# A convolutional scan kernel: two intermediates of the first layer move from SBUF to PSUM, and one gate eviction moves up in ScalarE's order

## What was changed

nT and T2 lose their places in `tmp` and are written to the two banks of pD, which delta's product has left by then; all that read them read pD. TensorE's next product into pD (`delta(u + 1)`) now waits for step "e4", the last reader of T2, in place of `g_done`. VectorE's wait for `g_done` stands ahead of nT in place of ahead of v. ScalarE evicts the second gate half of the unit ahead inside `first_squares`, after the two squares of nt and before the squares of d and D, in place of after all four. GpSimd's product p waits for its own "d" of the unit before.

```diff
@@ -536,7 +536,7 @@
         s_done = {n: sem(f"s_{n}") for n in S_OPS}
         block = ctx.enter_context(nc.Block())
 
-        NAMES = "p nt0 nt1 d0 d1 nT D E T2 e4 c1M c2M c1N c2N pN1 pN2 alpha beta".split()
+        NAMES = "p nt0 nt1 d0 d1 D E e4 c1M c2M c1N c2N pN1 pN2 alpha beta".split()
         tmp = sb("tmp", [P, len(NAMES), HALF])
 
         def t(name):
@@ -676,7 +676,7 @@
                     after(pe, out_done, 2 * (u - 1))
                     sums(u - 1)
                 if u + 1 < UNITS:
-                    pe.wait_ge(g_done, u + 1)
+                    pe.wait_ge(v_done, vn(u, "e4"))
                     delta(u + 1)
                 if u + 2 < UNITS:
                     pe.wait_ge(xn_done, u + 3)
@@ -739,6 +739,8 @@
                 act.wait_ge(p_done, pn(u, "nt"))
                 square("tt", pZ[:, 0, :], nt)
                 square("st", pZ[:, 1, :], nt, scale=-1.0, bias=s["half"][:, :])
+                if u + 1 < UNITS:
+                    gate(u + 1, 1)
                 act.wait_ge(p_done, pn(u, "d"))
                 square("D", t("D"), d)
                 act.wait_ge(s_done["D"], u + 1)
@@ -746,11 +748,11 @@
 
             def later_squares(u):
                 act.wait_ge(v_done, vn(u, "nT"))
-                square("TT", pZ[:, 0, :], t("nT"))
+                square("TT", pZ[:, 0, :], pD[:, 0, :])
                 act.wait_ge(v_done, vn(u, "c2M"))
-                square("sT", pZ[:, 1, :], t("nT"), scale=-1.0, bias=s["half"][:, :])
+                square("sT", pZ[:, 1, :], pD[:, 0, :], scale=-1.0, bias=s["half"][:, :])
                 act.wait_ge(v_done, vn(u, "T2"))
-                square("sq", pZ[:, 0, :], t("T2"), bias=s["half"][:, :])
+                square("sq", pZ[:, 0, :], pD[:, 1, :], bias=s["half"][:, :])
 
             normalise(0)
             normalise(1)
@@ -760,7 +762,6 @@
             softplus(0)
             gate(1, 0)
             first_squares(0)
-            gate(1, 1)
             for u in range(UNITS):
                 later_squares(u)
                 if u + 2 < UNITS:
@@ -775,8 +776,6 @@
                     gate(u + 2, 0)
                 if u + 1 < UNITS:
                     first_squares(u + 1)
-                if u + 2 < UNITS:
-                    gate(u + 2, 1)
             take(UNITS - 1)
 
         @block.vector
@@ -815,25 +814,25 @@
                 X = flat(pX[:, :, :])
                 v.wait_ge(p_done, pn(u, "d"))
                 v.wait_ge(s_done["tt"], u + 1)
-                step("nT", lambda: tsc(t("nT"), d, 2.0, K0, ALU.mult, ALU.subtract))
+                v.wait_ge(g_done, u + 1)
+                step("nT", lambda: tsc(pD[:, 0, :], d, 2.0, K0, ALU.mult, ALU.subtract))
                 v.wait_ge(s_done["st"], u + 1)
                 step("c2M", lambda: tsc(t("c2M"), K1, -0.25, d, ALU.add, ALU.subtract))
                 step("c1M", lambda: tsc(t("c1M"), nt, -1.0, d, ALU.add, ALU.mult))
                 v.wait_ge(bx_done, u + 1)
-                v.wait_ge(g_done, u + 1)
                 step("v", lambda: tts(X, gg[:, :], X, ALU.mult))
                 v.wait_ge(s_done["TT"], u + 1)
                 v.wait_ge(s_done["D"], u + 1)
-                step("T2", lambda: tsc(t("T2"), t("D"), -2.0, K0, ALU.mult, ALU.add))
+                step("T2", lambda: tsc(pD[:, 1, :], t("D"), -2.0, K0, ALU.mult, ALU.add))
                 v.wait_ge(s_done["sT"], u + 1)
                 step("c2N", lambda: tsc(t("c2N"), K1, -0.25, t("D"), ALU.add, ALU.subtract))
                 need("nT")
-                step("c1N", lambda: tsc(t("c1N"), t("nT"), -1.0, t("D"), ALU.add, ALU.mult))
+                step("c1N", lambda: tsc(t("c1N"), pD[:, 0, :], -1.0, t("D"), ALU.add, ALU.mult))
                 v.wait_ge(s_done["sq"], u + 1)
                 v.wait_ge(s_done["E"], u + 1)
                 step("b4", lambda: tsc(K0, K0, 0.75, t("E"), ALU.add, ALU.subtract))
                 need("c2N")
-                step("e4", lambda: tsc(K1, t("T2"), 1.0, t("E"), ALU.add, ALU.mult))
+                step("e4", lambda: tsc(K1, pD[:, 1, :], 1.0, t("E"), ALU.add, ALU.mult))
                 need("b4")
                 step("pN", lambda: tts(two("pN1"), view(K0, [0, 2], [1, HALF]), two("c1N"), ALU.mult))
                 need("pN")
@@ -884,6 +883,7 @@
                 g.wait_ge(fi_done, 2 * u + 2)
                 after(g, v_done, vn(u - 2, "n2"))
                 g.tensor_tensor(w2c(fa[par][:, :]), f, pair(tables[:, 0, :]), ALU.mult).then_inc(p_done, 1)
+                after(g, p_done, pn(u - 1, "d"))
                 g.tensor_tensor(half(t("p")), fr, fim, ALU.mult).then_inc(p_done, 1)
                 g.wait_ge(p_done, pn(u, "fa"))
                 g.tensor_tensor(half(nt), part(fa[par], 0), part(fa[par], 1), ALU.add).then_inc(p_done, 1)
```

## The program it belongs to

```python
forget_gate = jax.nn.sigmoid(x_ri @ Wf + bf + 2.0)
input_gate = jax.nn.sigmoid(x_ri @ Wi + bi)
delta = jax.nn.softplus(x_ri @ Wd + bd) * 0.1
...
inp_r = delta[..., :c] * input_gate[..., :c] * Bx_r
inp_i = delta[..., c:] * input_gate[..., c:] * Bx_i
def step(h_state, _):
    h_r, h_i = h_state
    Ah_r = Ar * h_r - Ai * h_i
    Ah_i = Ar * h_i + Ai * h_r
    return ((fg_r * Ah_r + inp_r, fg_i * Ah_i + inp_i), None)
(h_r, h_i), _ = jax.lax.scan(step, h0, None, length=T)   # T = 16
```

## Baseline

| | us |
|---|---|
| median of 3 runs | 1268.93 (1264.89 to 1271.1) |
| the profiled execution's own time | 1265.04 |
| its span, slowest core (core 3) | 1263.2 |
| spans of the eight cores | 1230.9 to 1263.2 |
| VectorE busy in the span | 937.9 (74%) |
| TensorE matmul busy | 944.7 (75%) |
| ScalarE busy | 855.5 (68%) |
| GpSimd busy | 722.4 (57%) |

### One profiled run, no edit

One profiled execution on the slowest core, in us unless ns is written; L12 is line 12 of the kernel. 1 busy time (PEld: TensorE's weight loads), 2 busy tenths in 40 slices (PEclk: granted clock), 3 DMA queues, 4 the chain that ended last, 5 costly groups with the idle time before them and its releaser, 6 DMA issues. The chain is left out here.

```text
span 1263.2 us, 12830 instructions; the slowest of 8 cores (1230.9 to 1263.2 us)
## 1 busy us (share of the span) xinstructions
PE 944.7 (75%) x4424; PEld 647.3 (51%) x4424; DVE 937.9 (74%) x1166; ACT 855.5 (68%) x994; POOL 722.4 (57%) x451
## 2 busy tenths in 40 slices
PE   3856042988888788888888885256888799969995
PEld 2534032666566566666666664122433344449995
DVE  2668935999999999999999998034667758953332
ACT  1657842777787778777877783124767678878784
POOL 0255638578778777877787773023434445528544
PEclk9866556799999999999999998668989999989998
DMA  6788893335455364526445330499999997636767
GB/s 187 233 249 281 282 315 92 71 92 158 125 155 138 103 195 122 165 87 191 125 122 163 112 104 34 143 211 234 220 225 234 233 200 175 146 142 226 218 222 260
DMA packets 128367, 220.76 MB, mean 175 GB/s; under 512 B 4996, under 2 KB 98206, under 8 KB 120350
## 3 DMA queue, kind: packets, MB, share of 16 engines
q1 hardware_dynamic: 128302, 219.94, 63.5%
HBM read 147.83 MB, written 72.09 MB: 174 GB/s over the span
## 5 line engine op out<-in xcount | busy, mean ns | idle before, releaser
L1080 PE MATMUL pC<-xn,tp 112*128 112x512 f32 x512 | 237.5, 620 | 34.9 <-DMA tp<-in_taps 33.4
L1286 POOL TENSOR_SCALAR xn<-xg,rstd_x,nmr_x 112x1024 f32<-112x1024 f32 (+1 forms) x128 | 121.3, 967 | 213.4 <-DMA xg<-x 95.8
L1080 PEld LDWEIGHTS pC<-xn,tp 112*128 112x128 f32 x512 | 98.5, 197 | 163.2 <-issue 114.7
L886 POOL TENSOR_TENSOR fa<-fi,stage 128x1024 f32<-128x1024 f32 x32 | 75.5, 2360 | 150.8 <-ACT fi L714 133.7
L618 PE MATMUL pZ<-first,xnT 128*128 128x256 f32 x512 | 138.4, 395 | 0.0
L726 ACT ACTIVATE ot<-pZ 128x1024 f32<-128x1024 f32 x32 | 62.8, 1962 | 108.9 <-PE pZ L633 98.9
L1415 POOL TENSOR_TENSOR x1t<-x1t,b_o 128x512 f32<-128x512 f32 x64 | 80.5, 1294 | 72.9 <-DMA x1t<-x1n 72.9
L1386 ACT ACTIVATE hT<-dT,bias_o,scale_o 64x512 f32<-64x512 f32 x128 | 100.2, 783 | 30.6 <-PE dT L1359 28.8
L618 PEld LDWEIGHTS pZ<-first,xnT 128*128 128x128 f32 x512 | 102.0, 199 | 24.2 <-issue 2.8
L652 PE MATMUL pZ<-av,kept 128*128 128x512 f32 x128 | 71.6, 642 | 52.5 <-ACT fi L714 45.4
L1132 ACT ACTIVATE zt<-pC 64x512 f32<-64x512 f32 x128 | 75.7, 592 | 45.5 <-PE pC L1080 43.2
(11 more groups left out here) (154 smaller groups left out, 2462.8 us busy)
## 6 DMA issues: line engine op xcount, KB each, us to landing
xg<-x SPq DMA_DIRECT2D x32, 896.0 KB, 11.3
stage<-in_x SPq DMA_DIRECT2D x8, 2048.0 KB, 10.9
stage<-in_x SPq DMA_DIRECT2D x16, 1024.0 KB, 7.1
stage<-btabs SPq DMA_DIRECT2D x64, 256.0 KB, 8.2
x<-ot SPq DMA_DIRECT2D x8, 2048.0 KB
x1t<-x1n SPq DMA_DIRECT2D x16, 1024.0 KB, 7.0
out_y<-x1t SPq DMA_DIRECT2D x16, 1024.0 KB, 9.0
xs<-x SPq DMA_DIRECT2D x29, 512.0 KB, 9.4
```

Source lines behind the costliest of these rows:

```text
L886: g.tensor_tensor(w2c(fa[par][:, :]), f, pair(tables[:, 0, :]), ALU.mult).then_inc(p_done, 1)
L1080: last = pe.matmul(pC[c % NPS][:, :], tp[g % NTP][:, cc, dist, :], xn[g % 2][:, cc, :, :, dist:dist + K], start=dist == 0, stop=dist == 1)
L1286: p.tensor_scalar(view(dst[:, 0, 0, b, to:to + 1], [B * (K + 1), BLK], [BLK * B * (K + 1), CG], [1, k1 - k0]), src[:, :, b, :, k0:k1], rst ...
```

## Timing with the edit

Change in run time: +1.3%.

| | before | after |
|---|---|---|
| median of 16 runs each, us | 1260.44 | 1273.24 |
| ratio after/before (95% interval) | | 1.0134 (1.0104 to 1.0163) |
| profiled execution: span of the slowest core | 1263.2 | 1273.1 |

The ratio compares only runs in the faster of the chip's two states, so it lies a little above the quotient of the medians of all runs (1.010). The change makes the kernel 1.3% slower. The stretch from 240 to 720 us, inside the first layer's loop, shows it best. This is the busy time by engine (TensorE matmul, weight load, VectorE, ScalarE, GpSimd, each with its count), then the granted clock, the DMA share and GB/s; it answers to the earlier trace rows.

A forecast was written before the change was run, and what follows sets the result against it. VectorE was taken as the bound of the first layer's loop, busy 469.57 of 480 us. From 1269 us, 34 saved over 32 units and 4 lost to c1M and new waits gave 1239 us, range 1227 to 1256.

The forecast's parts named there:

- VectorE's long steps: c1N and e4 in the first layer's loop: one input in PSUM saves 585 + 479 ns, 1.06 us a unit, 34 us.
- the size of the loss on c1M: First layer's loop: fa, now beginning near c1M, can lengthen it as it did c1N, up to 0.6 us a unit.
- some waits for ScalarE's squares: First layer's loop: they appear with VectorE faster; 4 us taken off for these and c1M's lengthening together.
- the earlier eviction: First layer's loop: gate eviction about 1.2 us earlier, d's squares out of the eviction-to-eviction loop, which stays below 17 us.
- delta's wait for e4: Expected to cost nothing; as strongest counter-case, delays softplus, gate eviction and first square 1.3 us a unit, 1277 us; slower 0.03.

## Afterwards

### Why the prediction was wrong

The prediction was 1239 us, range 1227 to 1256, faster with 0.90. The kernel became 1.34% slower. Unless another time is given, waits and means below are from the stretch from 240 to 720 us, in the first layer's loop, on the slowest core.

**The main cause.** The moved eviction lets GpSimd's fa (the product of the forget gate with a table) start at the moment at which VectorE's c1M (a coefficient made of nt and d) starts. The diff touches neither. c1M reads both inputs from SBUF; when fa is ahead of it by as little as 0.07 us, c1M takes 2.83 us in place of 0.68. This happens in about every second unit. With c1M reading one input from PSUM (it then leaves nt out and computes other values) and fa left as early as it is, the same kernel runs at a ratio of 0.973 to the kernel before in place of 1.013; with fa held back until c1M is done, at 0.976.

**Right: VectorE's long steps and why they were long.** The prediction read c1N and e4, which took both inputs from SBUF, as slowed by GpSimd's work at the same time and expected 1.06 us less a unit. They fell from 1277 and 1165 ns to 678 and 686, which is 1.08 us.

**The step that failed: the size of the loss on c1M.** The prediction saw that fa would begin near c1M and put the loss at "up to 0.6 us a unit", "as it did c1N". It took off only 4 us in all, for this and for new waits of VectorE, and gave no reason for so little: 0.6 us over 32 units would have been 19 us. And it took the 0.6 us of c1N for the price of a collision. The trace of the kernel before has c1N in the unit in which fa starts at 414.70 and takes 2.37 us:

```profile
416.31 1.31 DVE L831 SCALAR_TENSOR_TENSOR tmp<-tmp 128x512 f32<-128x512 f32 x1
```

c1N started when 0.76 us of fa were left, and it is 0.63 us longer than the 0.68 us of such a step alone: it was long only by the rest of fa. c1M starts at fa's beginning, so it waits for nearly all of it, 2.15 us. On average c1M rose by 1.10 us, which is 35 us over 32 units and by itself undoes the gain.

The size of a collision can be read off all these cases: the instruction that comes second grows by the rest of the other one less 0.13 to 0.14 us (c1N before: 0.76 left, 0.63 longer; c1M after: 2.29 left, 2.15 longer; fa behind a c1M that came first: 0.35 left, 0.21 longer; c1N with the moved eviction alone: 0.98 left, 0.85 longer, and 1.19 left, 1.06 longer).

The Trainium skill, page "SBUF — State Buffer", section "🔬 SBUF: two separate sides", calls the port pair that VectorE and GpSimd share "an exclusive lock, not a bandwidth split": a VectorE instruction with two SBUF inputs and a GpSimd instruction that reads SBUF shut each other out for the whole of the one that came first. The trace agrees both ways: c1M ended 0.54 us after fa when fa came first, and fa took 2.57 us in place of 2.36 when c1M came first.

**Missing from the prediction: TensorE's clock.** The prediction said that some waits for ScalarE's squares would appear, and priced them in the same 4 us. They came to 0.56 us a unit, 18 us. They come by way of TensorE. A unit with a collision delays "ba", the step that frees the banks for the gate products; TensorE is idle for 2.60 us, the granted clock is then 0.58 between 418 and 422 us (part of it at 1.2 GHz, half speed), four products take 1.91 in place of 1.03 us, and nT of the next unit waits 1.23 us. That lateness also lets c1M start ahead of fa the next time, which is why only every second unit collides. With one bank of delta's product computed twice (more work for TensorE, the same values) the clock stayed at 1.00 and that wait went, but c1M then collided in 24 of 25 units, ratio 1.024. So in a unit with a collision the wait of c1M, 2.1 us, is the larger part and the low clock the smaller, 1.1 us (20.3 us against 19.15 at full clock); but by making the next unit late the low clock also spared it the 2.1 us. With the low clock gone and the collision left, the kernel was slower, not faster.

**Right, but with a second side: the eviction.** The prediction expected the earlier eviction to shorten the loop through sums, take and softplus. TensorE's wait for the eviction (ahead of L652) did fall, from 41.8 to 13.0 us in 480. But its idle time then lay ahead of the gate products (L616), 51.6 in place of 28.6 us. The two groups before, then after:

```profile
L652 PE MATMUL pZ<-av,kept 128*128 128x512 f32 x105 | 57.2, 626 | 41.8 <-ACT fi L714 41.8
...
L616 PE MATMUL pZ<-b_parts,ones_b 128*128 128x512 bf16 x108 | 41.3, 382 | 28.6 <-DVE tmp L844 28.6
```

```profile
L652 PE MATMUL pZ<-av,kept 128*128 128x512 f32 x102 | 54.8, 619 | 13.0 <-ACT fi L714 13.0
...
L616 PE MATMUL pZ<-b_parts,ones_b 128*128 128x512 bf16 x101 | 44.0, 435 | 51.6 <-DVE tmp L843 51.6
```

With the moved eviction alone, nT and T2 left in SBUF, the kernel is slower by 3.3% than before: no collision on c1M at all, but a gap of 2.6 to 2.8 us in each unit of the slowest core, the low clock behind it in 16 of 26 units, and c1N at 1.53 us in the median. With the PSUM part alone it is slower by 1.7%: there the gap stands ahead of sums. So neither half pays alone; both together pay (0.973 to 0.976) once c1M is out of fa's way.

**The way in which it could have been slower was another one.** The prediction named delta's wait for e4 and gave 1277 us for it (its 1.3 us a unit was to be "more than is saved", yet the sum takes the 34 us off once more). The time came close to that by chance: with that wait as the only change the ratio is 0.9999. In the changed kernel delta does wait for e4, 0.87 us in a unit with a collision and not at all in the others, because the collision makes e4 late; ScalarE runs without a gap into the softplus behind it, so this wait does not set its start.

**Open.** In what measure the low clock, and not the order of work, makes the two halves slow was not isolated by a run. The traces give a first division, on the slowest core of each. With the moved eviction alone the ten units at full clock take 18.4 us, the 16 others 19.6 on average, where before has 17.9; so part of that loss is there at full clock (c1N at 1.53 in place of 1.28 us is over half of it). With the PSUM part alone most units at full clock take 17.3 us, less than before, and the 17 others 19.2 on average. Gap and clock are not tied by length alone: gaps of 2.60 us were each followed by the low clock in the changed kernel, gaps of 2.6 us with the moved eviction alone only in part of the units.

### What to carry to other kernels

When a step slowed by another engine is seen in a profile, the excess is about the rest of the other's instruction at that moment, not the price of meeting it: work out the full price as nearly the other's whole duration (here 2.15 us of 2.36), and check the start times of every step of the same kind against whatever the change moves. An eviction moved up by a microsecond moves the work of another engine with it; here a step that the diff does not touch ate the gain. A wait can be worth more than it costs: holding a GpSimd step back by 0.9 us gave 3.7%. And where two effects feed each other, removing the smaller one can lose time: with the low clock gone, the collision came in nearly every unit.

### What the runs showed of the hardware

- Start order decides: fa 0.07 us ahead of c1M makes c1M 2.83 us long; c1M 0.33 us ahead of fa makes fa 2.57 in place of 2.36 us and leaves c1M at 0.68. A lead of 0.10 us is enough for that (with the moved eviction alone: fa 2.81 us, c1M 0.68).
- The second of the two grows by what is left of the first less 0.13 to 0.14 us (2.29 us left and 2.15 longer, 0.76 and 0.63, 0.35 and 0.21).
- A VectorE step with one of two inputs in PSUM was not lengthened by the GpSimd step beside it: 0.68 us in every unit with fa running.
- TensorE idle for 1.5 us in each unit kept a granted clock of 1.00 (with fa held back); idle for 2.60 us in the changed kernel, it was followed by a stretch at 0.58. With the moved eviction alone, 10 of 26 gaps of 2.6 to 2.8 us left it at 1.00.
- More work on TensorE removed its low clock (0.96 to 1.00) and still made the kernel slower, since being on time brought c1M into the collision in nearly every unit.
